# First pass: projection by channel, factors spread by products, scan one pair earlier, two buffers of turned rows

## The edit

The projection now has `b_mat` as weights and 512 turned tokens as moving columns, and gives drive with states on the partitions. The factor `rms` of each token is laid over the 64 states by eight products of a broadcast column with the identity, copied by ScalarE, and multiplied in; the scan reads `drive` from SBUF. Drive, scan and outputs of a pair come one turn of the loop earlier. `xnT` has two buffers, with a semaphore each. The decay's set-up comes after the second pair's statistics, and the loads of the weights are in other turns of the loop.

```diff
@@ -168,24 +168,26 @@
     shift = sb("u_shift", [P, 2, 2, TILES])
     rms = sb("rms", [P, 2, 2, TILES])
     xn = sb("xn", [P, 2, TILES, D])
-    xnT = sb("xnT", [P, 2, SEQ])
-    drive = sb("drive", [P, TILES, 2, S])
+    xnT = sb("xnT", [P, 2, 2, SEQ])
+    drive = sb("drive", [2 * S, SEQ])
+    rms_all = sb("rms_all", [2 * S, SEQ])
     states = sb("states", [2 * S, SEQ])
 
...
-    xn_ready, xn_turned, xnT_ready, xT_in = sem("xn_ready"), sem("xn_turned"), sem("xnT_ready"), sem("xT_in")
-    projected, drive_ready, drive_turned, scanned = sem("projected"), sem("drive_ready"), sem("drive_turned"), sem("scanned")
+    xn_ready, xn_turned, xnT_ready, xT_in = sem("xn_ready"), sem("xn_turned"), sem("xnT_ready"), [sem(f"xT_in{h}") for h in range(2)]
+    projected, drive_ready, rms_spread, rms_copied, scanned = sem("projected"), sem("drive_ready"), sem("rms_spread"), sem("rms_copied"), sem("scanned")
     y_done, acc_ready, acc_out = sem("y_done"), sem("acc_ready"), sem("acc_out")
 
...
@@ -235,8 +239,8 @@
                 return
             to = w["xT"][:, 2 * m * (SEQ + 1):2 * (m + 1) * (SEQ + 1)].rearrange("p (g c) -> p g c", g=2)
             wait(sp, xnT_ready, 2 * m + 2)
-            sp.dma_start(to[0:WIN, :, 0:SEQ], xnT[0:WIN, :, :]).then_inc(xT_in, 16)
-            sp.dma_start(to[WIN:P, :, 1:SEQ + 1], xnT[WIN:P, :, :]).then_inc(xT_in, 16)
+            sp.dma_start(to[0:WIN, :, 0:SEQ], xnT[0:WIN, m % 2]).then_inc(xT_in[m % 2], 16)
+            sp.dma_start(to[WIN:P, :, 1:SEQ + 1], xnT[WIN:P, m % 2]).then_inc(xT_in[m % 2], 16)
 
         def store_sums(m):
             if not there(m):
@@ -254,7 +258,7 @@
             load(b)
         for dst, src in wqkvs:
             sp.dma_start(dst, src).then_inc(wqkv_in, 16)
-        for n in range(PAIR_STEPS + 3):
+        for n in range(PAIR_STEPS + 2):
             place_xT(n - 1)
             if there(n + 3):
                 load(2 * n + 6)
@@ -263,13 +267,22 @@
                 for dst, src in outs:
                     sp.dma_start(dst, src).then_inc(out_in, 16)
             if n == 2:
+                for dst, src in w1s:
+                    sp.dma_start(dst, src).then_inc(w1_in, 16)
+                for dst, src in norms:
+                    sp.dma_start(dst, src).then_inc(norm_in, 16)
+            if n == 3:
                 for dst, src in hidden:
                     sp.dma_start(dst, src).then_inc(hidden_in, 16)
-            if n == 3:
+            if n == 4:
+                for dst, src in w2s:
+                    sp.dma_start(dst, src).then_inc(w2_in, 16)
+            if n == 5:
                 for dst, src in last_in:
                     sp.dma_start(dst, src).then_inc(late_in, 16)
-            store_sums(n - 3)
-        sp.wait_ge(xT_in, 2 * 16 * PAIR_STEPS)
+            store_sums(n - 2)
+        for h in range(2):
+            sp.wait_ge(xT_in[h], 2 * 16 * PAIR_STEPS // 2)
         sp.wait_ge(acc_out, 16 * NB)
 
     @block.gpsimd
@@ -291,7 +304,7 @@
             nc.gpsimd.tensor_tensor(small[:, 3], small[:, 2], rstd[:, h], ALU.mult).then_inc(small_done, 1)
             wait(pool, small_done, at + 5)
             nc.gpsimd.tensor_scalar(small[:, 4], small[:, 3], 1e-6, None, ALU.add).then_inc(squares_ready, 1)
-            wait(pool, drive_ready, m - 1)
+            wait(pool, rms_spread, m - 1)
             pool.wait_ge(squares_ready, m + 1)
             nc.gpsimd.tensor_tensor(rms[:, h], small[:, 4], exponent[:, :, :], ALU.pow).then_inc(rms_ready, 1)
 
@@ -398,18 +411,16 @@
             if not there(m):
                 return
             dve.wait_ge(projected, 2 * (m + 1))
-            dve.wait_ge(rms_ready, m + 1)
-            wait(dve, drive_turned, m)
-            nc.vector.tensor_tensor(drive[:, :, :, :], p_proj[m % 2][:, :, :, :],
-                                    rms[:, m % 2].rearrange("p g t -> p t g").unsqueeze(3).to_broadcast([P, TILES, 2, S]),
-                                    ALU.mult).then_inc(drive_ready, 1)
+            dve.wait_ge(rms_copied, m + 1)
+            wait(dve, scanned, m)
+            nc.vector.tensor_tensor(drive[:, :], p_proj[m % 2][:, :], rms_all[:, :], ALU.mult).then_inc(drive_ready, 1)
 
         def scan(m):
             if not there(m):
                 return
-            dve.wait_ge(drive_turned, m + 1)
+            dve.wait_ge(drive_ready, m + 1)
             wait(dve, y_done, 2 * m)
-            nc.vector.tensor_tensor_scan(states[:, :], decay[:, :], p_drive[:, :], 0.0, ALU.mult, ALU.add).then_inc(scanned, 1)
+            nc.vector.tensor_tensor_scan(states[:, :], decay[:, :], drive[:, :], 0.0, ALU.mult, ALU.add).then_inc(scanned, 1)
 
         def add_sums(m):
             if not there(m):
@@ -428,32 +439,35 @@
             nc.vector.tensor_copy(w["ident_b"][:, :], w["ident"][:, :])
             nc.vector.tensor_copy(w["q_mask"][:, :, :], q_mask_raw[:, :, :])
 
-        def constants_of_hidden():
+            nc.vector.tensor_tensor(w["b2"][:, LAYERS - 1:LAYERS], w["b2"][:, LAYERS - 1:LAYERS], d_col[:, :], ALU.add)
+
+        def rest_of_w1():
             for l in range(LAYERS):
                 dve.wait_ge(w1_split, l + 1)
                 nc.vector.scalar_tensor_tensor(w["w1_lo"][:, l], w1_raw[:, l], ln_g[:, l:l + 1], w["w1_hi"][:, l].bitcast(F32),
                                                ALU.mult, ALU.subtract)
 
-            nc.vector.tensor_tensor(w["b2"][:, LAYERS - 1:LAYERS], w["b2"][:, LAYERS - 1:LAYERS], d_col[:, :], ALU.add)
+        def constants_of_hidden():
             dve.wait_ge(folded, 1)
             for rows, js in thirds:
                 nc.vector.tensor_copy(w["b1"][rows, :].rearrange("p l (a j) -> p l a j", a=2)[:, :, :, js], p_fold[rows, :, :, js])
 
         nc.vector.memset(w["xT"].rearrange("p (b c) -> p b c", b=NB)[WIN:P, :, 0:1], 0.0)
-        for n in range(PAIR_STEPS + 3):
+        for n in range(PAIR_STEPS + 2):
             statistics(n)
-            add_sums(n - 3)
-            scale_drive(n - 2)
             variances(n)
-            scan(n - 2)
-            if n == 0:
+            if n == 1:
                 set_up_decay()
+            add_sums(n - 2)
+            scale_drive(n - 1)
+            scan(n - 1)
             if n == 4:
                 rest_of_wqkv(0)
-            if n == PAIR_STEPS:
+            if n == 6:
+                rest_of_w1()
+            if n == PAIR_STEPS - 1:
                 constants_of_attention()
-            if n == PAIR_STEPS:
-                constants_of_hidden()
+        constants_of_hidden()
 
     @block.scalar
     def _(act):
@@ -466,18 +480,23 @@
                                             scale=rstd[:, h, g, t:t + 1], bias=shift[:, h, g, t:t + 1])
             last.then_inc(xn_ready, 1)
 
+        def copy_rms(m):
+            act.wait_ge(rms_spread, m + 1)
+            wait(act, drive_ready, m)
+            nc.scalar.copy(rms_all[:, :], p_rms[:, :]).then_inc(rms_copied, 1)
+
         def copy_turned(m, g):
             act.wait_ge(xn_turned, 2 * m + g + 1)
-            wait(act, projected, 2 * (m - 1) + g + 1)
-            wait(act, xT_in, 2 * 16 * m)
-            nc.scalar.copy(xnT[:, g], p_x[g][:, :]).then_inc(xnT_ready, 1)
+            wait(act, projected, 2 * (m - 2) + g + 1)
+            wait(act, xT_in[m % 2], 2 * 16 * (m // 2))
+            nc.scalar.copy(xnT[:, m % 2, g], p_x[g][:, :]).then_inc(xnT_ready, 1)
...
@@ -498,8 +518,9 @@
         for m in range(PAIR_STEPS):
             for g in range(2):
                 normalise(m, g)
-            for g in range(2):
-                copy_turned(m, g)
+            copy_turned(m, 0)
+            copy_rms(m)
+            copy_turned(m, 1)
             if m == 2:
                 round_wqkv(0)
             if m == 3:
@@ -525,22 +546,24 @@
             last.then_inc(xn_turned, 1)
 
         def project(m, g):
+
             if not there(m):
                 return
             pe.wait_ge(xnT_ready, 2 * m + g + 1)
             wait(pe, drive_ready, m - 1)
+            nc.tensor.matmul(p_proj[m % 2][S * g:S * (g + 1), :], b_mat[:, :], xnT[:, m % 2, g, :], start=True, stop=True).then_inc(projected, 1)
+
+        def spread_rms(m):
+
+            if not there(m):
+                return
+            pe.wait_ge(rms_ready, m + 1)
+            wait(pe, rms_copied, m)
             for t in range(TILES):
-                last = nc.tensor.matmul(p_proj[m % 2][:, t, g, :], xnT[:, g, P * t:P * (t + 1)], b_mat[:, :], start=True, stop=True)
-            last.then_inc(projected, 1)
-
-        def turn_drive(m):
-            if not there(m):
-                return
-            pe.wait_ge(drive_ready, m + 1)
-            wait(pe, scanned, m)
-            for t in range(TILES):
-                last = nc.tensor.transpose(p_drive[:, P * t:P * (t + 1)], drive[:, t].rearrange("p g s -> p (g s)"), w["ident"][:, :])
-            last.then_inc(drive_turned, 1)
+                for g in range(2):
```

(42 more changed lines are left out.)

## The program it belongs to

```python
xn = layernorm(x)                                   # per token
# state branch (first pass of the kernel)
u = xn * rsqrt(mean(xn * xn) + 1e-6) * norm_w       # rms norm: one factor per token
a = exp(-sigmoid(dt) * abs(A))                      # 64 states
h[t] = a * h[t - 1] + u[t] @ Bmat                   # scan over 512 tokens
y = (sigmoid(dt) * h) @ C + D
# network branch: two layers over all 16 sequences
f = xn
for l in range(2):
    f = f + local_attention(shift(f) @ wqkv[l]) @ wo[l]
    f = f + gated_mlp(layernorm(shift(f)), w1[l], w2[l])
out = x + y + f
```

## Where the time went without the edit

| what | value |
|---|---|
| time, median of 3 runs | 1393.23 us (1390.54 to 1393.65) |
| the profiled execution, its own time | 1394.42 us |
| span of its profile | 1392.5 us |
| busy in the span: PE, DVE, POOL, ACT | 93%, 91%, 77%, 66% |
| mean granted TensorE clock | 0.97 |
| granted clock, 30 to 40 us | 1.00 |
| granted clock, 50 to 90 us | 0.50 to 0.51 |
| first outputs (L553), start | 33.01 us, sixteen in 1.16 us |
| last outputs (L553), start | 99.12 us, sixteen in 2.08 us |
| first product of the layers (L1232), start | 109.11 us |

### One profiled run, no edit

How to read it: one execution, slowest core, us unless ns; L and a number is a source line. 1 busy time by engine, 2 the same in 40 slices (tenths; PEclk the granted TensorE clock), 3 DMA queues, 4 the chain that set the end, 5 groups by cost and what they waited for, 6 DMA issues and landing times.

```text
span 1392.5 us, 41537 instructions
## 1 busy us (share of the span) xinstructions
PE 1295.2 (93%) x14362; PEld 1060.1 (76%) x14362; DVE 1261.1 (91%) x2438; ACT 923.3 (66%) x1851; POOL 1076.3 (77%) x1235
## 2 busy tenths in 40 slices
PE   3776899999999999999999999999999999999974
PEld 3665778888888788788888888878888888888863
DVE  5456999999999999999999999999999999999972
ACT  3533577777676776777766766677776676767752
POOL 5545788888888888888888888888888888888851
PEclk9658999999999999999999999999999999999997
DMA  6641111101011101111011111111111111111100
GB/s 188 173 119 37 29 28 28 26 20 25 19 26 26 23 19 26 26 26 26 19 23 26 28 29 31 41 41 41 41 34 34 41 41 26 31 41 41 41 17 23
DMA packets 159703, 55.15 MB, mean 40 GB/s; under 512 B 121976, under 2 KB 156834, under 8 KB 159650
## 3 DMA queue, kind: packets, MB, share of 16 engines
q1 hardware_dynamic: 158738, 54.29, 16.5%
q10 hardware_dynamic: 912, 0.17, 0.1%
HBM read 12.49 MB, written 8.39 MB: 15 GB/s over the span
## 4 chain that ended last, share of the span: by engine, by line
PE 73%; DVE 10%; issue 6%; ACT 2%; POOL 1%; DVEq 1%; POOLq 0%; ACTq 0%
PE p_s L1302 7%; PE p_s L1292 6%; PE p_o L1313 4%; PE p_t L1319 4%; PE p_t L1254 4%; PE p_k L1313 4%; DVE rot L1041 3%; PE p_k L1263 3%; PE p_s L1284 2%; PE p_key L1232 2%; PE p_q L1319 2%; PE p_q L1232 2%; PE p_v L1233 2%; PE p_v L1232 2%; PE p_key L1234 2%
## 5 line engine op out<-in xcount | busy, mean ns | idle before, releaser
L790 POOL TENSOR_TENSOR qk_n<-rot 128x1024 f32<-128x1024 f32 x128 | 306.2, 2392 | 9.2 <-DVE rot L1041 8.6
L799 POOL TENSOR_TENSOR qk_n<-qk_n,rn 128x1024 f32<-128x1024 f32 x128 | 244.0, 1907 | 10.0
L807 POOL TENSOR_TENSOR oT_lo<-oT,oT_hi 128x512 fp32r<-128x512 f32 x128 | 164.5, 1286 | 10.4 <-ACT oT_hi L917 10.3
L1072 DVE TENSOR_REDUCE mx<-p_s 128x4 f32<-128x512 f32 x256 | 172.0, 682 | 0.5
L1079 DVE TENSOR_TENSOR below<-p_s,mx 128x512 f32<-128x512 f32 x256 | 169.5, 683 | 1.1
L902 ACT ACTIVATE probs<-p_s 128x512 f32<-128x512 f32 x256 | 146.0, 596 | 31.5 <-PE p_s L1302 25.1
L1041 DVE TENSOR_TENSOR rot<-p_q,turns 128x1024 f32<-128x1024 f32 x128 | 154.9, 1210 | 5.3 <-ACT sq L878 4.5
L1041 DVE TENSOR_TENSOR rot<-p_key,turns 128x1024 f32<-128x1024 f32 x128 | 155.6, 1215 | 1.4 <-POOL qk_n L790 1.3
L1051 DVE TENSOR_REDUCE ss<-sq 128x16 f32<-128x1024 f32 x128 | 155.1, 1212 | 1.0
L1302 PE MATMUL p_s<-ident,below 128*128 128x128 f32 x1024 | 149.0, 273 | 5.1 <-DVE below L1079 4.2
L910 ACT COPY oT<-p_t 128x512 f32<-128x512 f32 x128 | 74.5, 582 | 103.2 <-PE p_t L1319 103.2
(11 more groups left out here) (187 smaller groups left out, 3834.2 us busy)
## 6 DMA issues: line engine op xcount, KB each, us to landing
v_mix<-v_own SPq DMA_DIRECT2D x224, 128.0 KB, 2.7
u<-in_u SPq DMA_DIRECT2D x16, 256.0 KB, 4.7
xT<-xnT SPq DMA_DIRECT2D x16, 256.0 KB, 4.2
first_sums<-u SPq DMA_DIRECT2D x16, 256.0 KB, 4.3
acc<-first_sums SPq DMA_DIRECT2D x16, 256.0 KB, 3.1
out<-acc SPq DMA_DIRECT2D x16, 256.0 KB, 2.7
wqkv_raw<-in_wqkv SPq DMA_DIRECT2D x2, 768.0 KB, 8.9
w_raw<-in_w SPq DMA_DIRECT2D x2, 341.0 KB
```

The source lines that it names most:

```text
L790: nc.gpsimd.tensor_tensor(qk_n[:, r % 2].rearrange("p a (h d) -> p a h d", h=2), rot[:, 0].rearrange("p a (h d) -> p a h d", h=2), rot_swa ...
L799: nc.gpsimd.tensor_tensor(qk_n[:, r % 2], qk_n[:, r % 2], rn[:, r % 2].unsqueeze(2).to_broadcast([P, 2 * HEADS, DH]), ALU.mult).then_inc(q ...
L807: nc.gpsimd.tensor_tensor(oT_lo[:, :, at], oT[:, r % 2], oT_hi[:, :, at].bitcast(F32), ALU.subtract).then_inc(o_lo_ready, 1)
L1072: nc.vector.tensor_reduce(mx[:, g, :], p_s[g][:, :, :], AX.X, ALU.max).then_inc(max_done[g], 1)
```

## Timing with the edit

Faster: a run takes 1.2% less time than it did.

| what | before | after |
|---|---|---|
| time, median | 1392.99 us (4 runs) | 1377.27 us (1375.13 to 1378.6, 4 runs) |
| ratio to before, 95% interval | | 0.9879 (0.9854 to 0.9905) |
| the profiled execution, its own time | 1394.42 us | 1375.13 us |
| span | 1392.5 us | 1373.1 us |
| first outputs of the first pass, start | 33.01 us | 22.96 us |

The change made the kernel faster by 15.7 us. The two profiled executions stand 19.4 us apart. Of these, 109.11 - 90.40 = 18.7 us are there when the layers begin, so the gain was made in the first pass. At the last outputs the gain is 17.8 us: 10.05 us of it are there at the first outputs, and the seven steps from the first to the last outputs took 58.4 us instead of 66.1.

What follows compares the result with a forecast made beforehand. PE's chain in the first pass was taken as the bound: first outputs at 25.6 us + 7 steps x 9.4 + 3 for the fold = 94.4 us instead of 99.1, so 4.7 us less, 1388.5 us; range 1372 to 1402.

Steps and rivals of the forecast that it cites:

- the side: Whole kernel: whether it gets faster; chances faster 0.50, the same 0.20, slower 0.30.
- the new step: Steady step of the first pass: 11.4 us at half clock, some 7.4 at full; longer or, at full clock, about equal.
- the wait of 2.3 us: Each first-pass step: PE stands idle 2.3 us because projection, drive, scan and outputs now close in one step.
- Half of the steps were to run at either clock: First pass: half the steps at half clock, half at full, so 9.4 us a step on average.
- the fold: First pass: the fold (4.77 us) falls partly into PE's new hole, costing 3 us.
- as many again for the spread: PE: new products have the sixteen projections' moving columns and as many again; projection 2.6 us, spread 2.2 at half clock.
- The first outputs were to come at 25.6 us: Start of the first pass: second pair's statistics ahead of the decay's set-up, scan a step earlier; 25.6 us instead of 33.0.
- The scan a pair earlier: Edges of the first pass: with the earlier statistics, it brings first outputs at about 25.6 us instead of 33.0.
- The second buffer: First pass: it takes away ACT's 8.43 us wait for the xT transfer, worth some 5 us on PE.
- The strongest way to slower: First pass: clock halved in all steps, 512 columns at full column price; ends 9 us later, 1402 us; slower 0.30.

## Afterwards

### Why the prediction was right about the side and short of the size

The main cause of the gain is TensorE's clock in the first pass. Before, the granted clock was 0.50, which is 1.2 GHz, from 46 to 89 us, and 0.72 on average from 14 us to the end of the last outputs. After the change it was 0.90. With the old projection and the turned drive put back alone, and all else as changed, the clock was 0.68, a step took 10.69 us, and the kernel took 1394.65 us, as long as before the change (ratio 0.9998). With useless products of 512 columns added to that kernel, the clock was 0.87 and it took 1386.65 us, 8.0 us less for more work. The other part of the gain is the earlier start of the first outputs, 22.96 us instead of 33.01, from the order of the set-up and the scan. Without the better clock it brought nothing: with the old projection back the first outputs came 7.8 us earlier than before, the last ones only 3.0 us.

The Trainium skill says in "TensorE: Matmul & The Clock Gate", section "What's actually happening", that the default state is the throttled one and activity releases it. The first rows of the pass agree: four turns took 1.09 us there and 0.66 us later. A busy row of the engine was not enough here: before the change PE was busy 10.00 of 10 us from 60 to 70 us at a clock of 0.50.

Point by point:

- At equal clock the new step was to be longer or about equal. Right. Forecast were 7.4 us at full clock; the trace had 7.20, against 6.8 before. The 7.4 is not what its terms give, though: the outputs, both turns, the spread and the projection were put at 9.1 us at half clock, and half of that with the wait of 2.3 us makes 6.9. At half clock the projection and the spread were put at 2.6 and 2.2 us and took 2.50 and 1.98, and the wait for VectorE measured 2.09.
- Half of the steps were to run at either clock, so 9.4 us on average. This is the step that failed: the right mechanism priced with a clock that was guessed. Nothing in the sum said which form would hold the clock. Seven steps and 3 us for the fold were to take 68.8 us; from the first to the last outputs the trace had 81.32 - 22.96 = 58.4 us. That is 10.4 of the 14.7 us that the profiled executions gained beyond the forecast (19.4 less 4.7), and 3 of the 10.4 are the fold's. Five of the seven steps ran at full clock and took 7.15 to 7.20 us, the other two 12.77 and 9.71. The side was in part luck: at the clock that the old form kept, the same moves gained nothing (1394.65 us).
- The products were to have as many moving columns as the old ones, and as many again for the spread. Wrong, by reading rows as products. The trace has two rows for each of these products: the old form has eight products of 64 columns in sixteen rows, the new one two of 512 in four. So the projection streams 1024 columns a pair instead of 512, and the spread another 1024 where the turn of drive had 512. The price came out fair in spite of it (1.82 us for the projection at full clock, 1.94 before), since with few columns the row and not its columns sets the price: sixteen rows took 1.94 us with 64 columns each and 1.83 us with 128. The doubled columns are one thing that sets the two forms apart, and the forecast took them as equal.
- The first outputs were to come at 25.6 us instead of 33.0. Right in kind, and 2.6 us better: 22.96. The first turns of the pass already began at 14.63 us instead of 16.63.
- The scan a pair earlier was to gain at the edges. Hardly: with the scan put back one pair later, and all else as changed, the first outputs came at 24.01 us, 1.05 us later, and the kernel took 1370.01 us, 7 us less. PE then had steps without a hole, one of them of 5.35 us. This part of the change is a loss in its present company.
- The second buffer was to be worth about 5 us. With one buffer the kernel took 1381.72 us, some 4 us more, with intervals that overlap (0.9897 to 0.9955 against 0.9854 to 0.9905). Not contradicted, not settled.
- The fold was to cost 3 us. Nothing here: it ended at 62.98 us, and the outputs behind it waited for the scan until 64.40.
- The strongest way to slower was a clock that stays halved. It is what the old form did in the new order: the clock was 0.50 from about 33 to 70 us there, and 0.68 on average.

What isn't shown: what the clock follows. The forms differ in columns, weight loads and gaps together; the runs show only that the kernel with added products kept the clock up and that cutting a product in four did not lose it. Nor was the new form run alone, in the old order.

### What to carry to other kernels

Where a stage has TensorE busy all the time and the granted clock is still 0.50, price each form at both clocks, and run one that does the same work in another form even if it is no cheaper; here a form that streams twice the columns, 2048 a pair instead of 1024, cost about the same at full clock and took 17.4 us less, 1377.27 instead of 1394.65 us, with a clock of 0.90 instead of 0.68. Test it cheaply by adding products whose results are overwritten: if the kernel gets faster, as here by 8.0 us, look at the granted clock (0.87 instead of 0.68 here). And after moving a stage up in a software pipeline, run the kernel with that move alone undone: the hole it opened, here 2.1 us a step, may cost more in every step than it saves once at the end.

### What the runs showed of the hardware that was not expected

- The scan over 512 columns took 1.22 to 1.27 us when GpSimd left it alone, but 3.43 us when GpSimd's subtraction of 3.43 us (59.89 to 63.32 us) was already running; it began at 60.97 and ended at 64.40, 1.08 us behind the other. Its two inputs now both lie in SBUF; before, one lay in PSUM, and VectorE's additions at 79.47 us, with one input in PSUM, took the usual 1.29 us beside the same GpSimd operation. The Trainium skill says in "SBUF — State Buffer", section "Who interferes with whom", that a VectorE instruction with two SBUF inputs contends with a GpSimd instruction that reads SBUF and that the later one blocks. The trace agrees: 64.40 - 63.32 = 1.08 us, about a scan's own length after GpSimd was through. The first scan of the changed kernel, slowed to 1.67 us, did the same:

```profile
20.56 1.27 POOL L315 TENSOR_TENSOR turns<-rot_raw,scales 128x512 f32<-128x512 f32 x1
...
21.23 1.67 DVE L423 TENSOR_TENSOR_SCAN states<-decay,drive 128x512 f32<-128x512 f32 x1
```

This scan ended at 22.90 us, 1.07 us behind GpSimd's 21.83. With one buffer of turned rows a scan took 3.77 us and ended at 67.81 us, again 1.08 us behind GpSimd's subtraction. No run was made to test it.

- Two products of 512 columns that write different halves of the 128 output rows ran together when both could start: 1.08 us for the pair of them, in the kernel with products added. That is no more than one alone took, 1.07 us, in the kernel with the scan one pair later. In the changed kernel it was 1.82 us, where the second starts 0.74 us later because it waits for ScalarE's copy.
